# Routing ahead of the first attention, late constants ahead of the first pack, expert groups one step earlier and the packs two steps later in SyncE's queue

## The chip, the cores and the metric

One NeuronCore of a Trainium2 chip runs the kernel. The metric is device time in microseconds. The engines are TensorE (PE; its weight loads are shown as PEld), VectorE (DVE), ScalarE (ACT), GpSimd (POOL) and SyncE (SP), which only issues DMAs here. Each runs its own program in the order in which it is written, and waits on semaphores.

## The reference, cut to what matters

Two layers work on `x` of 4 sequences of 512 tokens, width 128. Each layer adds attention times a gate, and the gate is the SiLU of a mixture of experts.

```python
x = L0_attn_x                                  # (4, 512, 128)
xn = _layernorm(x)
s = _L0_attn_ref(xn, ...)                      # 16 heads of 8, window 64, fitness per head and token
logits = xn @ gate_w + gate_b                  # L0_ffn: 8 experts
_, topk_idx = jax.lax.top_k(logits, 2)
e_star = jnp.max(topk_idx, axis=-1)            # one expert for a token
h = jax.nn.gelu(xn @ w1[e] + b1[e], approximate=False); y = h @ w2[e] + b2[e]
x = x + s * _silu(2 * y)
xn = _layernorm(x)
s = _L1_attn_ref(xn, ...)                      # layernorm, blended windows, out projection, MLP of 512
g = _silu(_L1_ffn_ref(xn, ...))                # argmax of 8 experts, relu
x = x + s * g
```

## The kernel before, in words

**Periods and steps.** After a prologue, every engine's program runs over ten periods of eleven steps; `at(p, k)` is step k of period p, written (p, k) below. In period p, steps 0 to 7, stand the first pass of attention (`scores0`, `tanh`, `reduce0`) of layer 0's sequence p - 1, and in steps 3 to 10 the second pass (`logits0`, `exp`, `weigh0`) of sequence p - 2. So periods 1 to 4 hold the first passes of sequences 0 to 3. Steps 8, 9 and 10 finish the fitness (`inverse_sum`, `turn_fitness`, `spread_fitness`, `fit_q`). Layer 1 follows in the same way from period 5 on. Projections of the next sequence stand in between: `project0` in steps 0 and 1, `mean_square` and `values0` in step 2, `rms_inverse` in step 3, `normalise` of q and of k in steps 4 and 5.

**Packs.** q and k are split by VectorE into three bf16 parts (`split`), and a pack of 12 DMAs of 64 KB lays the parts out for the scores: `pack0(b, 0)` for q and `pack0(b, 1)` for k of sequence b (line 298). For sequence 0 k is packed by GpSimd's queue, everything else by SyncE's. `pack_fit` (6 small DMAs and 12 of 64 KB) does the same for the second pass.

**Experts.** Each token goes to one expert. Routing on VectorE is `keep_gates`, `pick_expert`, `tile_experts` (which expert a tile of 128 sorted tokens belongs to) and `positions`; TensorE's `count_routes` stands between. GpSimd then scatters `xn` by `pos` into `sorted_x` with 16 indirect DMAs (`scatter`). 24 tiles are worked in 12 groups of two a layer. `GROUP_AT` gives the step of each group: in that step `pe_turn`, `act_turn`, `pe_up`, `vec_bias` and `act_hidden`, in the next `pe_down`, `act_out` and `pool_bias`. `pe_turn` stands first in its step on TensorE, ahead of that step's scores, and waits for the group's loads. SyncE waits at the step in `FIRST_LOADS` for the experts' numbers and for the scatter, then loads groups 0 and 1 (two expert blocks `wblock` of 578 KB and one `xg` of 128 KB each). Two steps after a group's step it waits for the group's result, stores it, and loads the group after next (`ex.store`, `ex.load`). There are two sets of buffers. After the last group GpSimd gathers the rows back (`gather`), and `join` adds them at `JOIN_AT`.

**Constants.** The blob `third` (layer 1's weights, 913.5 KB) and the blob `edges` (352 KB) are read by `fold_biases` and `out_bias` on TensorE, `keep_folded` and `keep_out_bias` on VectorE, and the scaling of three weight blocks on GpSimd (line 1517).

Of the kernel before, what the change touches and what calls it, by code (L numbers as in the profile page):

```python
# [14 lines left out]
B, T = 4, 512  # L15
# [31 lines left out]
def at(p, k):  # L47

    return STEPS * p + k


GROUP_AT = [at(1, 7), at(1, 9), at(2, 0), at(2, 2), at(2, 4), at(2, 6), at(2, 8), at(2, 10), at(3, 1), at(3, 3), at(3, 5), at(3, 7),
            at(7, 2), at(7, 4), at(7, 6), at(7, 8), at(7, 10), at(8, 1), at(8, 3), at(8, 5), at(8, 7), at(8, 9), at(9, 0), at(9, 2)]
GROUP = {s: g for g, s in enumerate(GROUP_AT)}
FIRST_LOADS = {at(1, 6): 0, at(7, 0): 1}
JOIN_AT = [at(4, 2), at(4, 8), at(5, 4), at(6, 2)]
JOIN = {s: c for c, s in enumerate(JOIN_AT)}
PROJECT_AT = [at(4, 5), at(5, 1), at(6, 0), at(7, 0)]
# [41 lines left out]
def block_kernel(nc, a, out, dbg):  # L100
    with ExitStack() as ctx:
# [291 lines left out]
        ex = Experts()  # L393
# [61 lines left out]
        def tensor_program(te):  # L455
# [192 lines left out]
            def out_bias():  # L648
                te.wait_ge(g1.folded, 1)
                misc.take(te, g1.bo, 1)  # L650
                te.matmul(M[:, 0:D], fold[:, 2:3].broadcast_to([P, P]), W["L1_wo"], start=True, stop=True).then_inc(g1.fold, 1)
# [130 lines left out]
            turn_norm(0, 3)  # L782
            gates(0, 2)
            gates(0, 3)
            for p in PERIODS:
                b0, b1, c = p - 1, p - 5, p - 7
                for k in range(STEPS):
# [25 lines left out]
                        project_out(g1, 1, b1 - 1, 0)  # L813
                    if 0 <= b1 - 2 < B and k < 3:
                        project_out(g1, 1, b1 - 2, 1 + k)
                    if s == at(1, 0):
                        fold_biases()
                    if s == at(1, 1):
                        out_bias()
                        count_routes(0)  # L820
                    if 1 <= b0 + 1 < B:
                        if k < 2:
                            project0(b0 + 1, k)
# [56 lines left out]
        def scalar_program(ac):  # L880
# [103 lines left out]
            for p in PERIODS:  # L984
                b0, b1, c = p - 1, p - 5, p - 7
                for k in range(STEPS):
                    s, u = at(p, k), k - 3
                    if s in GROUP:
                        ex.act_turn(ac, GROUP[s])
                    if 0 <= b0 - 1 < B and u >= 0:  # L990
                        exp(f, 0, b0 - 1, u)
                    if 0 <= b1 - 1 < B and u >= 0:
                        exp(g1, 1, b1 - 1, u)
                    if 0 <= b0 < B and k < NU:
                        tanh(b0, k)
                    if 1 <= b0 + 1 < B:
                        if k < 2:
                            keep_in0(b0 + 1, k)
                        if k == 3:
                            root_of(b0 + 1)  # L1000
                    for n in range(B):
                        if s == JOIN_AT[n]:
                            join_tanh(0, n)
                        if s == JOIN_AT[n] + 2:
                            keep_turned(1, n)
                        if s - PROJECT_AT[n] in (0, 1):
                            keep_in1(n, s - PROJECT_AT[n])
                    if 0 <= b1 < B and k in (2, 4):
                        keep_values1(b1, k // 2 - 1)
                    if s in GROUP:  # L1010
                        ex.act_hidden(ac, GROUP[s])
                    if 0 <= c < B:
                        if k == 5:
                            mlp_keep_turned(c)
                        if k in (6, 7):
                            mlp_hidden(c, k - 6)
                    if 0 <= b0 - 1 < B:
                        if u in (3, 5, 7):
                            keep_head(f, b0 - 1, u // 2 - 1)
                        if u in (2, 4, 6):  # L1020
                            keep_context(f, b0 - 1, u // 2 - 1)
                    if 0 <= b1 - 1 < B:
                        if u in (5, 7):
                            keep_head(g1, b1 - 1, u // 2 - 2)
                        if u in (2, 4, 6):
                            keep_context(g1, b1 - 1, u // 2 - 1)
                    if 0 <= b0 - 2 < B and k == 0:
                        keep_head(f, b0 - 2, 3)
                    if 0 <= b1 - 2 < B and k in (0, 1):
                        keep_head(g1, b1 - 2, 2 + k)  # L1030
                    if s - 1 in GROUP:
                        ex.act_out(ac, GROUP[s - 1])
                    if s in LAST_JOIN:
                        join_tanh(1, LAST_JOIN[s])
                    if k == STEPS - 1:
                        if 0 <= b0 - 1 < B:
                            keep_context(f, b0 - 1, NT - 1)
                        if 0 <= b1 - 1 < B:
                            keep_context(g1, b1 - 1, NT - 1)


        def vector_program(dv):
# [320 lines left out]
            rms_inverse(0)  # L1363
            normalise(0, 0)
            normalise(0, 1)
            for p in PERIODS:
                b0, b1, c = p - 1, p - 5, p - 7
                for k in range(STEPS):
# [18 lines left out]
                        keep_out1(b1 - 1, 0)  # L1387
                    if 0 <= b1 - 2 < B and k < 3:
                        keep_out1(b1 - 2, 1 + k)
                    if s == at(1, 0):  # L1390
                        keep_gates(0)
                        pick_expert(0)
                        keep_folded()
                    if s == at(1, 1):
                        keep_out_bias()
                        got = tile_experts(0)
                    if s == at(1, 2):
                        positions(got)
                    if 1 <= b0 + 1 < B:
                        if k == 2:  # L1400
                            mean_square(b0 + 1)
# [45 lines left out]
        def gpsimd_program(po):  # L1447
# [62 lines left out]
            for h in range(2):  # L1510
                po.dma_start(sorted_x[h * (NXT // 2) * P:(h + 1) * (NXT // 2) * P, :].rearrange("(n p) d -> p n d", p=P),
                             moe[:, 0:NXT // 2 * D].rearrange("p (n d) -> p n d", d=D)).then_inc(filled, 16)
            pack(po, K0[0], kh, K_TERMS, f.kpart, 0, f.kld0)
            po.wait_ge(g1.folded, 1)
            ln = W["L1_ln"]
            for w_, z in ((W["L1_wqk"], 0), (W["L1_wv"], 0), (W["L1_mw1"], 2)):
                nc.gpsimd.tensor_scalar(w_, w_, ln[:, z:z + 1], None, ALU.mult).then_inc(g1.scaled, 1)
            po.wait_ge(filled, 32)
            scatter(0)
            for p in PERIODS:  # L1520
                c = p - 7
                for k in range(STEPS):
# [21 lines left out]
        def sync_program(sp):  # L1544
# [57 lines left out]
            for kp in K0[0:3]:  # L1602
                for par in range(2):
                    sp.dma_start(kp[64 * par + SPLIT:64 * par + SPLIT + 3, :, :], a["ones3"].bitcast(BF16)).then_inc(ones_in, 16)
            pack0(0, 0)
            load_blob("third")
            load_blob("edges")
            for p in PERIODS:
                b0, b1, c = p - 1, p - 5, p - 7
                for k in range(STEPS):  # L1610
                    s = at(p, k)
                    if 1 <= b0 + 1 < B and k in (4, 5):
                        pack0(b0 + 1, k - 4)
                    for n in range(B):
                        if s - PROJECT_AT[n] in (1, 2):
                            pack1(n, s - PROJECT_AT[n] - 1)
# [10 lines left out]
                    if s - 2 in GROUP:  # L1627
                        g = GROUP[s - 2]
                        ex.store(sp, g)
                        if g % NG + 2 < NG:  # L1630
                            ex.load(sp, g + 2)
                    if 0 <= b0 < B and k == 10:
                        pack_fit(b0)
                    if 0 <= b1 < B and k == 10:
# [141 lines left out]
```

## Time and profile before

| | |
|---|---|
| runs shown | 788.07 us median of 3, 779.06 to 792.73 |
| profiled execution | 788.81 us |
| its span in the trace | 786.2 us |
| mean granted clock of TensorE | 0.708 of full speed |
| PE busy | 506.5 us (64%) |
| DVE, ACT, POOL busy | 330.4, 259.5, 125.7 us |
| DMA | 63.57 MB, mean 81 GB/s |

The profile is one execution. "Idle before" of a row, in brackets, is how long the engine stood still ahead of it and what ended that. A row that merges several instructions gives the start of the first. The chain of work that ended last is followed back from the end.

### The profile page before, as it was taken

The page shows a single profiled execution, that of the slowest core. Times are in us where ns is not written, and L with a number is a line of the kernel's source. Part 1 is how long each engine was busy: PE and PEld are TensorE (multiplying, and loading weights), DVE is VectorE, ACT ScalarE, POOL GpSimd, SP SyncE. Part 2 cuts the span into 40 slices and gives each one's busy share as a digit, 9 for nine tenths or more (in the row PEclk, how much of TensorE's full clock was granted, in tenths as well). Part 3 has the DMA queues.
Part 4 walks back from the last instruction along what each step waited for, and adds up shares of the span by engine and source line. Part 5 has one row for each costly group of instructions (what it writes and reads, how often), then busy time and mean ns, then how long its engine had stood idle before and what let it go on. Part 6 is the DMA issues. An engine that isn't in the chain of part 4 may idle for free.

```text
span 786.2 us, 16301 instructions
## 1 busy us (share of the span) xinstructions
PE 506.5 (64%) x6899; PEld 370.1 (47%) x6904; DVE 330.4 (42%) x760; ACT 259.5 (33%) x349; POOL 125.7 (16%) x142
## 2 busy tenths in 40 slices
PE   4326306565786762868577858868998889806835
PEld 2323205354554541644344535646687668703633
DVE  6235805345352371368856376334224431201141
ACT  3002302343552442425314233114532562305212
POOL 5302600000000000071111110611000100062000
PEclk9555557867795776667656756559788998866657
DMA  7720382704555127040545130155133523210010
GB/s 215 109 54 8 81 178 79 188 1 117 115 150 113 49 54 134 8 90 9 67 63 71 18 69 16 53 177 138 64 112 105 167 77 86 81 48 15 2 40 14
DMA packets 49552, 63.57 MB, mean 81 GB/s; under 512 B 9396, under 2 KB 41012, under 8 KB 49460
## 3 DMA queue, kind: packets, MB, share of 16 engines
q1 hardware_dynamic: 46440, 55.97, 30.6%
q0 software_dynamic: 3040, 6.56, 3.4%
q8 instruction: 54, 0.88, 0.5%
q14 instruction: 18, 0.15, 0.1%
HBM read 38.33 MB, written 8.26 MB: 59 GB/s over the span
## 4 chain that ended last, share of the span: by engine, by line
PE 36%; DVE 20%; SPq 12%; issue 11%; DMA 9%; ACT 7%; POOL 5%; ACTq 0%; DVEq 0%; POOLq 0%
SPq L298 9%; DMA xg<-sorted_x 6%; PE ps_turn L357 4%; PE ps_turn L348 3%; DVE tsum L1201 3%; PE ps_proj L616 2%; PE ps_proj L767 2%; PE ps_score L696 2%; PE ps_score L759 2%; DVE gm L1198 2%; POOL moe L1466 2%; ACT pT L907 2%; POOL sorted_x L1460 2%; PE ps_proj L741 2%; DMA qT<-xs 2%
## 5 line engine op out<-in xcount | busy, mean ns | idle before, releaser
L1198 DVE TENSOR_REDUCE gm<-ps_score 128x8 f32<-128x1024 f32 x32 | 39.1, 1222 | 132.0 <-ACT pT L907 132.0
L391 POOL TENSOR_TENSOR ys<-ys,wblock 128x256 f32<-128x256 f32 x24 | 17.4, 726 | 381.2 <-ACT ys L376 381.2
L916 ACT ACTIVATE pT<-ps_score 128x1024 f32<-128x1024 f32 x64 | 65.6, 1025 | 30.7 <-PE ps_score L724 16.4
L357 PE MATMUL ps_turn<-wblock,xn 128*128 128x128 f32 x384 | 62.6, 330 | 6.7 <-ACT xn L370 6.7
L1291 DVE TENSOR_REDUCE gm<-ps_score 128x16 f32<-128x1024 f32 x32 | 39.1, 1221 | 66.0 <-PE ps_score L696 66.0
L357 PEld LDWEIGHTS ps_turn<-wblock,xn 128*128 128x128 f32 x384 | 58.4, 240 | 11.4 <-ACT xn L370 9.7
L348 PE MATMUL ps_turn<-xgT,wblock 128*128 128x128 f32 x384 | 61.8, 328 | 0.6 <-ACT xgT L365 0.6
L348 PEld LDWEIGHTS ps_turn<-xgT,wblock 128*128 128x128 f32 x384 | 58.5, 240 | 3.9 <-issue 2.4
L340 PE MATMUL ps_turn<-first,xg 128*128 128x128 f32 x48 | 11.6, 331 | 68.8 <-DMA xg<-sorted_x 68.8
L370 ACT ACTIVATE xn<-xn 128x1024 f32<-128x1024 f32 x24 | 25.4, 1057 | 89.7 <-DVE xn L384 89.7
L907 ACT ACTIVATE pT<-ps_score 128x1024 f32<-128x1024 f32 x32 | 32.7, 1021 | 47.0 <-PE ps_score L553 46.3
L340 PEld LDWEIGHTS ps_turn<-first,xg 128*128 128x128 f32 x48 | 6.6, 166 | 70.4 <-DMA xg<-sorted_x 70.3
L1460 POOL DMA_INDIRECT sorted_x<-xn,pos x32 | 31.5, 985 | 45.9 <-DVE pos L1153 36.8
L1201 DVE TENSOR_REDUCE tsum<-pT 128x8 f32<-128x1024 f32 x32 | 38.7, 1209 | 0.0
L384 DVE TENSOR_TENSOR xn<-ps_turn,wblock 128x512 f32<-128x512 f32 x48 | 31.9, 684 | 15.6 <-PE ps_turn L348 15.2
L616 PE MATMUL ps_proj<-first,ctxT 128*128 128x128 f32 x128 | 27.4, 350 | 17.0 <-ACT ctxT L925 17.0
L1310 DVE RECIPROCAL wtot<-ps_proj 128x32 f32<-128x32 f32 x16 | 5.7, 357 | 76.3 <-PE ps_proj L616 76.3
L1466 POOL DMA_INDIRECT moe<-sorted_y,pos x32 | 30.4, 951 | 14.3 <-issue 9.1
L741 PE MATMUL ps_proj<-pT,v 128*18 128x64 f32 x1024 | 26.3, 255 | 9.5 <-DVE xsT L1314 8.3
L365 ACT ACTIVATE xgT<-ps_turn 128x256 f32<-128x256 f32 x24 | 9.2, 382 | 68.5 <-PE ps_turn L340 68.4
L934 ACT ACTIVATE headT<-ps_proj 128x128 f32<-128x128 f32 x32 | 8.8, 273 | 65.9 <-PE ps_proj L630 38.0
L925 ACT ACTIVATE ctxT<-ps_proj 128x512 f32<-128x512 f32 x32 | 19.1, 596 | 32.0 <-PE ps_proj L741 20.7
(294 smaller groups left out, 1013.5 us busy)
## 6 DMA issues: line engine op xcount, KB each, us to landing
wblock<-in_L_we SPq DMA_DIRECT2D x48, 578.0 KB, 4.4
qT<-xs SPq DMA_DIRECT2D x48, 64.0 KB
xg<-sorted_x SPq DMA_DIRECT2D x24, 128.0 KB, 5.7
sorted_y<-ys SPq DMA_DIRECT2D x24, 128.0 KB, 1.9
q2raw<-xn SPq DMA_DIRECT2D x48, 64.0 KB
eq<-xs SPq DMA_DIRECT2D x36, 64.0 KB
ek<-xl SPq DMA_DIRECT2D x36, 64.0 KB
sorted_x<-moe POOLq DMA_DIRECT2D x2, 768.0 KB, 6.3
```

What stands on the lines that cost most here:

```text
L298: eng.dma_start(dst[r:r + HD, :, :], parts[64 * par:64 * par + 64, s, :]).then_inc(loaded, 16)
L348: ins = te.matmul(bank[:, c * P:(c + 1) * P], w1[:, 2 * (g % 2) + n, c * P:(c + 1) * P], xgT[:, n, :], start=True, stop=True)
L357: ins = te.matmul(EX[:, n * P:(n + 1) * P], hT[:, n, c * P:(c + 1) * P], w2[:, 2 * (g % 2) + n, c * D:(c + 1) * D], start=(c == 0), stop=( ...
L616: ins = te.transpose(CT[:, j * P:(j + 1) * P], ctxT[:, j * P:(j + 1) * P], ident)
L741: ins = te.matmul(o, v[:, b % 2, m, 18 * h:18 * h + 18], pT[:, n % 2, 64 * h:64 * h + 64], start=True, stop=True)
L907: nc.scalar.activation(th[:, n % 2, :], SLOT[PLACE["p1", 0, b, n]], ACT.Tanh, scale=0.5).then_inc(f.th, 1)
L916: nc.scalar.activation(pT[:, n % 2, :], SLOT[PLACE["p2", L, b, u]], ACT.Exp).then_inc(s.p, 1)
L1198: nc.vector.tensor_reduce(gmx[b % 2][:, t, :].rearrange("p (a r) -> p a r", a=2)[:, :, 4 * hf:4 * hf + 4], SLOT[PLACE["p1", 0, b, n]].rear ...
L1201: nc.vector.tensor_reduce(tsum[:, t, :].rearrange("p (a r) -> p a r", a=2)[:, :, 4 * hf:4 * hf + 4], th[:, n % 2, :].rearrange("p (a j k) ...
L1291: nc.vector.tensor_reduce(gm[:, b % 2, :].rearrange("p (a m r) -> p a m r", a=2, m=NU)[:, :, m, :], SLOT[PLACE["p1", 1, b, m]].rearrange(" ...
L1460: po.indirect_dma_start(out=sorted_x, out_offset=bass.IndirectOffsetOnAxis(ap=pos[:, t:t + 1], axis=0), in_=xn[:, t * D:(t + 1) * D], in_o ...
L1466: po.indirect_dma_start(out=moe[:, t * D:(t + 1) * D], out_offset=None, in_=sorted_y, in_offset=bass.IndirectOffsetOnAxis(ap=pos[:, t:t + ...
```

## The change

It has six parts.

1. The routing of layer 0 and the work on layer 1's biases stand in the prologue of TensorE and VectorE, ahead of period 1, instead of in steps (1, 0) to (1, 2).
2. SyncE issues `third` and `edges` ahead of the first pack instead of behind it.
3. GpSimd scatters ahead of scaling layer 1's weights instead of behind it.
4. SyncE's first expert loads stand at (1, 2) instead of (1, 6), and the 12 groups of layer 0 stand one step earlier ((1, 6) to (3, 6) instead of (1, 7) to (3, 7)), with their stores and later loads. Layer 1's groups keep their steps.
5. `pack0(b, .)` of sequences 1 to 3 stands in steps 6 and 7 on SyncE, behind stores and loads of the step, instead of in steps 4 and 5 ahead of them.
6. ScalarE's `act_hidden` stands behind `mlp_hidden`, `keep_head` and `keep_context` of its step instead of ahead of them, in both layers.

```diff
-GROUP_AT = [at(1, 7), at(1, 9), at(2, 0), at(2, 2), at(2, 4), at(2, 6), at(2, 8), at(2, 10), at(3, 1), at(3, 3), at(3, 5), at(3, 7),
+GROUP_AT = [at(1, 6), at(1, 8), at(1, 10), at(2, 1), at(2, 3), at(2, 5), at(2, 7), at(2, 9), at(3, 0), at(3, 2), at(3, 4), at(3, 6),
-FIRST_LOADS = {at(1, 6): 0, at(7, 0): 1}
+FIRST_LOADS = {at(1, 2): 0, at(7, 0): 1}
...
             gates(0, 3)
+            fold_biases()
+            count_routes(0)
+            out_bias()
...
             normalise(0, 1)
+            keep_gates(0)
+            pick_expert(0)
+            keep_folded()
+            got = tile_experts(0)
+            positions(got)
+            keep_out_bias()
...
+            po.wait_ge(filled, 32)
+            scatter(0)
             po.wait_ge(g1.folded, 1)
...
-            po.wait_ge(filled, 32)
-            scatter(0)
...
-            pack0(0, 0)
             load_blob("third")
             load_blob("edges")
+            pack0(0, 0)
...
-                    if 1 <= b0 + 1 < B and k in (4, 5):
-                        pack0(b0 + 1, k - 4)
...
+                    if 1 <= b0 + 1 < B and k in (6, 7):
+                        pack0(b0 + 1, k - 6)
```

SyncE's queue from the last early constant to the third group's loads. `qT<-xs` is `pack0(0, 0)`, `eq<-xs` and `ek<-xl` are `pack0(1, 0)` and `pack0(1, 1)`, `wblock` and `xg` are a group's loads, `sorted_y<-ys` is a store. Before:

```order
L1604 DMA v<-in_ones 3x4096 x2
L298 DMA qT<-xs 8x8x512 x12
L1547 DMA third<-in_third 128x1827
L1547 DMA edges<-in_edges 128x1408
L298 DMA eq<-xs 8x8x512 x12
L298 DMA ek<-xl 8x8x512 x12
L325 TENSOR_LOAD expert
L325 ISA x2
L326 ISA
L326 DMA wblock<-in_L_we 128x1156
```

And of the change:

```order
L1599 DMA v<-in_ones 3x4096 x2
L1542 DMA third<-in_third 128x1827
L1542 DMA edges<-in_edges 128x1408
L298 DMA qT<-xs 8x8x512 x12
L325 TENSOR_LOAD expert
L325 ISA x2
L326 ISA
L326 DMA wblock<-in_L_we 128x1156
```

The two constants stand ahead of the first pack. The loads of groups 0 and 1 stand directly behind it, and the 24 DMAs of sequence 1's packs stand behind those loads.

TensorE around the steps (1, 5) to (1, 10). `xg` is `pe_turn`, `xgT` is `pe_up`, `wblock,xn` is `pe_down`, line 553 the scores, 559, 564 and 570 the fitness of sequence 0:

```order
 L523 MATMUL ps_proj<-rmsn,spread 128x128 x4
+L340 MATMUL ps_turn<-first,xg 128x128 x2
 L541 MATMUL ps_score<-masks 128x512 x2
 L553 MATMUL ps_score<-kT,qT 64x128 x16
-L340 MATMUL ps_turn<-first,xg 128x128 x2
+L348 MATMUL ps_turn<-xgT,wblock 128x128 x8
 L541 MATMUL ps_score<-masks 128x512 x2
 L553 MATMUL ps_score<-kT,qT 64x128 x16
-L348 MATMUL ps_turn<-xgT,wblock 128x128 x8
+L357 MATMUL ps_turn<-wblock,xn 128x128 x8
+L340 MATMUL ps_turn<-first,xg 128x128 x2
 L559 MATMUL ps_proj<-inv,ones 128x64 x2
```

The turn of group 0, which waits for the first loads, stood ahead of the last scores of sequence 0 and now stands ahead of the last but one. Up to the fitness there is one `pe_down` and one `pe_turn` more than before.

## Rows read from the trace of the kernel before

**Rows 1.** Timeline of 0 to 90 us: start, duration, engine, line, operation, idle

```profile
7.52 0.70 SPq L1604 DMA_DIRECT2D v<-in_ones  x2
...
21.92 7.97 SPq L298 DMA_DIRECT2D qT<-xs  x12
...
24.21 3.42 PE L474 MATMUL ps_proj<-first,xnT 128*128 128x8 f32 x16
...
25.23 6.73 POOL L298 DMA_DIRECT2D kT<-xl  x12 [9.68 <-DVE xl L302]
...
29.94 0.55 SPq L1547 DMA_DIRECT2D third<-in_third  x1
...
47.38 0.14 PEld L539 LDWEIGHTS ps_score<-masks 128*128 128x128 bf16 x2 [19.85 <-issue]
...
52.60 0.28 DVE L1098 TENSOR_TENSOR gate<-ps_proj,second 128x128 f32<-128x128 f32 x1
...
57.82 0.15 DVE L1273 TENSOR_SCALAR fold<-fold 128x1 f32<-128x1 f32 x1
```

**Rows 2.** DMA issues up to 60 us: KB each, median us to landing

```profile
third<-in_third SPq DMA_DIRECT2D x1, 913.5 KB, 17.2
kT<-xl POOLq DMA_DIRECT2D x12, 64.0 KB, 6.9
```

**Rows 3.** Busy time by stretch: start:end, length, engines, PEclk, DMA share, GB/s

```profile
35.00:40.00 5.00, 0.00 (x0) 0.00 (x0) 0.00 (x0) 0.00 (x0) 0.00 (x0) 0.50 1.08 118
```

**Rows 4.** Timeline of VectorE, 63 to 160 us: routing, and period 2's first reduce

```profile
65.07 0.28 DVE L1277 TENSOR_TENSOR bout<-ps_proj,third 128x128 f32<-128x128 f32 x1
...
70.14 0.18 DVE L1143 TENSOR_SCALAR expert<-expertf 128x24 int32<-128x24 f32 x1
...
72.48 0.16 DVE L1147 TENSOR_SCALAR tiles<-last 128x8 f32<-128x8 f32 x1
...
73.97 0.17 DVE L1153 CAST pos<-posf 128x16 int32<-128x16 f32 x1
...
140.54 1.23 DVE L1198 TENSOR_REDUCE gm<-ps_score 128x8 f32<-128x1024 f32 x1 [4.73 <-ACT pT L907]
```

**Rows 5.** Timeline of GpSimd: first and last of the 16 scatters

```profile
75.01 1.12 POOL L1460 DMA_INDIRECT sorted_x<-xn,pos  x1 [13.86 <-DVE pos L1153]
...
94.52 0.97 POOL L1460 DMA_INDIRECT sorted_x<-xn,pos  x1 [0.30 <-issue]
```

**Rows 6.** Chain of work, 505 to 545 us: layer 1's last scatter to its landing

```profile
514.21 2.23 DMA sorted_x<-xn,pos
```

**Rows 7.** Timeline of SyncE's queue, 88 to 112, then 180 to 205, then 280 to 308

```profile
96.12 7.83 SPq L298 DMA_DIRECT2D ek<-xl  x12
...
106.95 0.43 SPq L327 DMA_DIRECT2D xg<-sorted_x  x1
...
181.29 8.12 SPq L298 DMA_DIRECT2D qT<-xs  x12
...
294.42 8.23 SPq L298 DMA_DIRECT2D kT<-xl  x12
```

**Rows 8.** Timeline of TensorE: turns of groups 0, 3, 5 and 11, downs of 0 and 1

```profile
116.06 0.69 PE L340 MATMUL ps_turn<-first,xg 128*128 128x128 f32 x2 [25.90 <-DMA xg<-sorted_x]
...
124.73 3.78 PE L357 MATMUL ps_turn<-wblock,xn 128*128 128x128 f32 x16 [1.79 <-ACT xn L370]
...
133.50 2.05 PE L357 MATMUL ps_turn<-wblock,xn 128*128 128x128 f32 x16 [0.79 <-ACT xn L370]
...
154.52 0.69 PE L340 MATMUL ps_turn<-first,xg 128*128 128x128 f32 x2 [7.24 <-DMA xg<-sorted_x]
...
200.50 0.69 PE L340 MATMUL ps_turn<-first,xg 128*128 128x128 f32 x2 [12.99 <-DMA xg<-sorted_x]
...
314.41 0.69 PE L340 MATMUL ps_turn<-first,xg 128*128 128x128 f32 x2 [12.35 <-DMA xg<-sorted_x]
```

**Rows 9.** The tile xg over the whole span: its 24 loads, issue to landing

```profile
DMA to landing us min/median/max: 5.3/5.7/9.1
```

More of the change, by code:

```diff
@@ L815, in tensor_program @@
                         project_out(g1, 1, b1 - 2, 1 + k)
[L816 to L820, printed above, removed]
                     if 1 <= b0 + 1 < B:
@@ L1009, in scalar_program @@
                         keep_values1(b1, k // 2 - 1)
-                    if s in GROUP:
-                        ex.act_hidden(ac, GROUP[s])
                     if 0 <= c < B:
@@ L1026, in scalar_program @@
                             keep_context(g1, b1 - 1, u // 2 - 1)
+                    if s in GROUP:
+                        ex.act_hidden(ac, GROUP[s])
                     if 0 <= b0 - 2 < B and k == 0:
@@ L1389, in vector_program @@
                         keep_out1(b1 - 2, 1 + k)
[L1390 to L1398, printed above, removed]
                     if 1 <= b0 + 1 < B:
```

## The prediction, made before the changed kernel was run

> **What bounds the kernel now.** No engine is full: TensorE, the busiest, is busy 64% of the span. So I read what TensorE waits for. I began with the chain of work that ended last, which names SyncE's pack issues (line 298) and the landing of `xg` among its largest shares, and then went through the timeline of the first 330 us. Four things stand out.
>
> First, nothing computes between the prologue and the first scores. TensorE's gate matmuls end at 27.6, SyncE issues the q pack from 21.92 and GpSimd the k pack from 25.23 to 31.96, and the scores begin at 47.38 after 19.85 us of idling [rows 1]. In that hole the DMA engines are full (share 1.08) [rows 3]: `third` is issued at 29.94 [rows 1] and takes 17.2 us to land, beside pack DMAs of 6.9 [rows 2].
>
> Second, VectorE's routing then stands between the reduces of steps 0 to 2. Its pieces run 52.60 to 57.97 [rows 1], 65.07 to 70.32 and 72.48 to 74.14 [rows 4], together 5.4 + 5.3 + 1.7 = 12.3 us.
>
> Third, the first expert group is late. `pos` is there at 74.1 [rows 4], the 16 scatters go from 75.01 to 95.5 [rows 5], SyncE is busy with the k pack of sequence 1 until 103.95, issues `xg` at 106.95 [rows 7], and TensorE, which stopped at 90.2, goes on at 116.06 after 25.90 us [rows 8]. The whole kernel stands in those 25.90.
>
> Fourth, three later turns wait too: 7.24, 12.99 and 12.35 us [rows 8]. Each is a load that SyncE could issue only behind pack DMAs of 8 us (181.29 for 8.12, 294.42 for 8.23) [rows 7], while loads land in 5.3 to 9.1 us [rows 9].
>
> **The change, part by part.** *Routing ahead of attention.* It can begin when the gates are there, 27.6 [rows 1], and VectorE would idle there anyway. Work of 12.3 us less 0.5 for `bout`, which comes behind `positions`, plus 1 for TensorE's `count_routes` in between (an estimate, two matmuls and a hand-over each way) ends at 27.6 + 12.8 = 40.4. `fold_biases` needs `third`. It is issued at 8.2, and even with the 17.2 us that it took under load it lands at 25.4, before 27.6 [rows 1, 2]. So its wait costs nothing; without that cover every microsecond would hit the scores and the routing behind it.
>
> *The first scores.* The last k DMA is issued at 31.4, and with 6.9 us [rows 1, 2] lands at 38.3, against 47.3 now; it can be no earlier than its issue at 31.4, and no later than now. TensorE then needs what it needed from 47.38 to 90.2, 42.8 us, less the 12.3 us of routing, so 30.5 [rows 1, 4, 8]. It reaches step (1, 6) at 69, or 78 with no gain from the pack.
>
> *First group.* From `pos` at 40.4 GpSimd needs 1.0 to begin and 20.5 for 16 scatters (75.01 to 95.5) [rows 4, 5]: 61.9. The only landing of a last scatter that a row shows is 2.2 [rows 6]: 64.1. SyncE's queue holds nothing else now, since the 24 pack DMAs stand behind the loads. From the end of its pack to the issue of `xg` were 3.0 us [rows 7]: 67.1. Landing took 116.06 - 106.95 = 9.1, the largest of the 24 [rows 7 to 9]: 76.2. So TensorE takes up group 0 at 76.2 instead of 116.06, **39.9 us** earlier. The first scores are off this path by 7 us (69 against 76.2), and cost or give nothing beyond it.
>
> A smaller landing is possible. The Trainium skill, DMA: Bandwidth & Descriptors, section "Issuing engines are not separate DMA queues", says that transfers of all issuing engines interleave on the same 16 DMA engines, so the 9.1 us held a share for the k pack's tail, and with the packs behind the loads the landing should be nearer the 5.7 median; by it the sum would be 3.4 us better. The trace agrees as far as the first pack goes, where `third` from SyncE's queue and GpSimd's pack were in flight together. I keep the 9.1.
>
> *The packs of sequence 1* are issued behind both groups' loads, at 64.1 + 6.5 (an estimate from two groups at 3.0 each and a gap), so 70.6 to 86.4 by two packs of 7.9 [rows 7], landed by 93. Their first user, period 2's first score, comes some 2 us before its reduce. That reduce stands 140.54 - 116.06 = 24.5 us behind group 0's turn [rows 4, 8], and by the extra `pe_down` of 3.8 (below) 28.3 in the new order: at 104.5, so the score at 102. The packs are hidden by 9. Behind them stand the store of group 0 and the load of group 2, so `xg` of group 2 lands at about 95, and in the new order its turn stands ahead of `spread_fitness`.
>
> *Groups one step earlier.* Period 1 gets one group more and period 2 one less. Its `pe_down` costs 3.8 us at the lower clock [rows 8] in the one and saves as much in the other: zero.
>
> *Later waits.* At (2, 1) group 3's load is issued ahead of the 12 us of `pack_fit`; of the 7.24 I leave 2.0 and count **5.2**. In steps 6 and 7 the q and k packs start when SyncE has just finished a load and has nothing to do until the next group's result, about two steps on; an 8 us pack fits. I count the **13.0** and the **12.4** [rows 8] as gone. Lower end nothing, upper end all 32.6.
>
> *ScalarE's `act_hidden`* moves behind copies of under 1 us each that TensorE waits for. Nothing in the rows prices that; it can give or take one copy a group. I take zero.
>
> *What comes back.* A new order makes new waits. Two places are in sight: group 2's turn at (1, 10), behind 16 us of packs, and group 4's at (2, 3), whose load now stands behind `pack_fit`. I allow one median landing, 5.7 [rows 9], and 3.9 for the other, a third of `pack_fit`'s 12: **9.6 us**.
>
> Sum: -39.9 - 5.2 - 13.0 - 12.4 + 9.6 = -60.9. Against the profiled execution's 788.8 us (its span of 786.2 and 2.6 around it) that is 727.9. It is 0.7 above the median of 788.07, so the same holds for that: **728 us**. Nothing after period 3 depends on absolute time, so the gain should reach the end.
>
> **The rivals.** *(A) The later waits stay.* Group loads may be late because result, store and load take too long, not because of packs. For it: group 3's load at (2, 2) waited 7.24 with a store in front; against it: in both large waits pack DMAs of 8 us directly precede the load. Then only 39.9 less 9.6 is left, or 39.9 without new waits: 749 to 758.
>
> *(B) Better than forecast.* No new wait and the landing of 5.7: 788.8 - 70.5 - 3.4 = 715. A shorter wait also leaves TensorE at its higher clock: the `pe_down` behind the long wait took 3.78 us and the next 2.05 [rows 8], a difference of 1.7 that comes on top for each of four waits: down to 708. The Trainium skill, TensorE: Matmul & The Clock Gate, section "Part 1: The HAM clock gate", says that an idle array falls to 1.2 GHz; the trace agrees, with a granted clock of 0.50 in the empty stretch from 35 to 40.
>
> *(C) The change doesn't do what it says.* The routing is early, but the scatter or the loads are not, since something else in GpSimd's or SyncE's queue holds them, such as the zero fill of `sorted_x` ahead of the scatter. Against it: nothing in SyncE's queue but a wait. If the first group comes only at 104 + 9, the gain is small: 775 to 795.
>
> *(D) Slower.* One mechanism: `pe_turn` stands first in its step, so each late load now stops TensorE for the scores too. 11 turns follow group 0's. If each waits on average 61 / 11 = 5.5 us more than now, the gain is gone; from (61 + 16) / 11 = 7.0 us it is slower by over 2%, 805. The median landing alone, 5.7, is of that size, which speaks for it; that only four of the twelve turns of layer 0 waited over 5 us before speaks against.
>
> **How the numbers follow.** Forecast (715 to 745) 0.58, A 0.22, B below 715 0.08, C 0.08, D 0.04. The forecast's own end of 745 is the sum with half of the later waits left. Leaving out 0.2 in all, mostly C, D and half of B, the range is 708 to 760. 2% is 15.8 us, about what a measurement of this kernel tells from no change, since its three runs spread by 13.7. Faster by more than that holds the forecast, A and B, and a part of C: 0.89. Same: 0.08. Slower: 0.03.
>
> **What would show it.** Right: first scores before 42, `pos` near 40, the scatters from 41 to 62, group 0's turn at 74 to 78, first reduce of period 2 near 104.5 (140.54 now), no turn in periods 2 and 3 idle for more than 6 us. Wrong: scatters that start late, a load of `xg` issued behind a pack and a turn waiting over 8 us for it, or a wait for packs at the head of period 2, 3 or 4. If the period lengths of layer 1 change by more than a few microseconds, `act_hidden`'s place counted, and I have mis-sized it.

## The result, and the profile after

| | before | changed |
|---|---|---|
| median of 10 runs, us | 788.4 (779.1 to 793.5) | 697.4 (693.7 to 700.1) |
| profiled execution, us | 788.8 | 702.4 |
| its span, us | 786.2 | 700.6 |
| PE busy, us | 506.5 | 498.6 |
| mean granted clock of TensorE | 0.708 | 0.734 |

The ratio is 0.887, with an interval of 0.884 to 0.891: 91 us faster by the medians, 89 by the ratio. Here and below, medians are of all runs, while ratios and their intervals leave out runs in the slower state, over 1.5% above the fastest of the same kernel. I had forecast 728 and a range of 708 to 760, so the direction was right and the size too small.

The page of the changed kernel: busy shares, TensorE and its granted clock by slices, and the chain of work that ended last.

```profile
PE 498.6 (71%) x6899; PEld 363.8 (52%) x6904; DVE 330.7 (47%) x760; ACT 259.6 (37%) x349; POOL 125.3 (18%) x142
...
PE   4745677777677887857877678689978997318835
...
PEclk9566897898757855665567665598998999756657
...
PE 32%; issue 24%; DVE 18%; POOL 8%; DMA 7%; ACT 5%; SPq 5%; POOLq 0%; ACTq 0%; DVEq 0%
```

That chain in the kernel before:

```profile
PE 36%; DVE 20%; SPq 12%; issue 11%; DMA 9%; ACT 7%; POOL 5%; ACTq 0%; DVEq 0%; POOLq 0%
```

The same work is busy for nearly the same time; what went is mostly TensorE's idling. Of the 85.6 us between the two spans, 7.9 are less busy time of TensorE for the same 6899 instructions, at a mean granted clock of 0.734 instead of 0.708. SyncE's queue had 12% of the chain before and has 5% of it now.

The timeline of the changed kernel, 25 to 75 us, answers to [rows 1, 4, 5].

```profile
27.60 0.29 DVE L1096 TENSOR_TENSOR gate<-ps_proj,second 128x128 f32<-128x128 f32 x1 [0.82 <-PE ps_proj L474]
...
40.09 0.17 DVE L1151 CAST pos<-posf 128x16 int32<-128x16 f32 x1
...
41.13 1.08 POOL L1455 DMA_INDIRECT sorted_x<-xn,pos  x1 [9.27 <-DVE pos L1151]
...
42.97 0.14 PEld L539 LDWEIGHTS ps_score<-masks 128*128 128x128 bf16 x2 [9.03 <-DMA qT<-xs]
...
60.20 0.96 POOL L1455 DMA_INDIRECT sorted_x<-xn,pos  x1 [0.30 <-issue]
...
63.52 1.49 SPq L326 DMA_DIRECT2D wblock<-in_L_we  x2
```

Routing fills the hole in which VectorE had nothing to do. `pos` is there at 40.3 instead of 74.1, and the scatters run from 41.1 to 61.2 instead of from 75.0 to 95.5.

The DMA issues of its first 60 us (KB each, median us to landing), to set beside [rows 2]:

```profile
third<-in_third SPq DMA_DIRECT2D x1, 913.5 KB, 10.5
...
kT<-xl POOLq DMA_DIRECT2D x12, 64.0 KB, 6.1
```

`third` is issued at 7.85 in this execution, lands at 18.4, well ahead of its user at 27.4.

SyncE's queue, 72 to 110 us, and TensorE's turns of groups 0, 2 and 7 with the first down, to set beside [rows 7, 8]:

```profile
76.42 8.27 SPq L298 DMA_DIRECT2D ek<-xl  x12
84.89 0.39 SPq L333 DMA_DIRECT2D sorted_y<-ys  x1
86.35 1.66 SPq L326 DMA_DIRECT2D wblock<-in_L_we  x2
88.05 0.44 SPq L327 DMA_DIRECT2D xg<-sorted_x  x1
```

```profile
70.39 0.44 PE L340 MATMUL ps_turn<-first,xg 128*128 128x128 f32 x2 [1.19 <-DMA xg<-sorted_x]
...
79.85 3.78 PE L357 MATMUL ps_turn<-wblock,xn 128*128 128x128 f32 x16 [5.66 <-ACT xn L370]
...
93.25 0.44 PE L340 MATMUL ps_turn<-first,xg 128*128 128x128 f32 x2 [2.31 <-DMA xg<-sorted_x]
...
163.52 0.44 PE L340 MATMUL ps_turn<-first,xg 128*128 128x128 f32 x2 [2.26 <-DMA xg<-sorted_x]
```

Group 0's turn waits 1.19 us instead of 25.90. In periods 2 and 3 no turn waits over 2.3, where 7.24, 12.99 and 12.35 stood. Between the first scores and period 5 TensorE's longest wait is now 5.66 us, at group 0's down, and it waits there for a GELU and not for a load.

Where the time went can be read off the first reduce of each period on VectorE. The lead is the start before less the start after, from one profiled execution of each kernel.

| point | before | changed | lead |
|---|---|---|---|
| group 0's turn | 116.1 | 70.4 | 45.7 |
| period 2, first reduce | 140.5 | 101.1 | 39.4 |
| period 3 | 235.8 | 179.4 | 56.4 |
| period 4 | 340.0 | 264.3 | 75.7 |
| period 5 | 401.9 | 327.4 | 74.6 |
| period 7 | 509.0 | 434.5 | 74.6 |
| period 8 | 595.6 | 513.2 | 82.4 |
| end of span | 786.2 | 700.6 | 85.6 |

The lead is won in three places: ahead of group 0, in periods 2 and 3, and from period 7 on. From group 0's turn to period 2 it shrinks by 6.3, as the new order has one `pe_down` and one `pe_turn` more there. Periods 4 to 6 hold no expert group, and there it neither grows nor shrinks by more than about a microsecond.

### The profile page after: what moved, and what is told of

It reads as the page before. It is cut to its first block, busy times and chain, and to the rows that moved or that the text cites. A ratio compares the mean times of both kernels' runs of the same rounds, so it can differ in the third digit from the quotient of the medians.

```text
span 700.6 us, 16301 instructions
## 1 busy us (share of the span) xinstructions
PE 498.6 (71%) x6899; PEld 363.8 (52%) x6904; DVE 330.7 (47%) x760; ACT 259.6 (37%) x349; POOL 125.3 (18%) x142
## 4 chain that ended last, share of the span: by engine, by line
PE 32%; issue 24%; DVE 18%; POOL 8%; DMA 7%; ACT 5%; SPq 5%; POOLq 0%; ACTq 0%; DVEq 0%
DMA xg<-sorted_x 5%; POOL sorted_x L1455 4%; PE ps_turn L348 3%; PE ps_turn L357 3%; PE ps_proj L609 2%; PE ps_proj L616 2%; POOL moe L1461 2%; SPq L298 2%; PE ps_score L759 2%; PE ps_proj L767 2%; PE ps_score L696 2%; DVE tsum L1199 2%; DVE gm L1196 2%; PE ps_proj L741 1%; PE ps_proj L658 1%
## 5 line engine op out<-in xcount | busy, mean ns | idle before, releaser
L357 PE MATMUL ps_turn<-wblock,xn 128*128 128x128 f32 x384 | 61.9, 328 | 11.6 <-ACT xn L370 11.6
L357 PEld LDWEIGHTS ps_turn<-wblock,xn 128*128 128x128 f32 x384 | 58.1, 239 | 17.1 <-ACT xn L370 15.3
L348 PE MATMUL ps_turn<-xgT,wblock 128*128 128x128 f32 x384 | 59.5, 320 | 0.2 <-ACT xgT L365 0.2
L348 PEld LDWEIGHTS ps_turn<-xgT,wblock 128*128 128x128 f32 x384 | 56.1, 231 | 3.1 <-issue 2.0
L609 PE MATMUL ps_proj<-pT,v 128*32 128x256 f32 x256 | 28.4, 520 | 11.8 <-DVE head L1254 11.7
L1461 POOL DMA_INDIRECT moe<-sorted_y,pos x32 | 30.7, 961 | 24.6 <-DMA sorted_y<-ys 15.5
L741 PEld LDWEIGHTS ps_proj<-pT,v 128*18 128x18 f32 x1024 | 19.2, 113 | 19.8 <-issue 14.8
L750 PE MATMUL ps_proj<-first,sqq 128*128 128x128 f32 x16 | 3.9, 393 | 32.8 <-DVE sqq L1340 32.8
```

Source lines behind the costliest of these rows:

```text
L348: ins = te.matmul(bank[:, c * P:(c + 1) * P], w1[:, 2 * (g % 2) + n, c * P:(c + 1) * P], xgT[:, n, :], start=True, stop=True)
L357: ins = te.matmul(EX[:, n * P:(n + 1) * P], hT[:, n, c * P:(c + 1) * P], w2[:, 2 * (g % 2) + n, c * D:(c + 1) * D], start=(c == 0), stop=( ...
L609: ins = te.matmul(o, v0[b % 2][:, u, 32 * g:32 * g + 32], pT[:, n % 2, par * 512 + hf * 256:par * 512 + hf * 256 + 256], start=True, stop= ...
L741: ins = te.matmul(o, v[:, b % 2, m, 18 * h:18 * h + 18], pT[:, n % 2, 64 * h:64 * h + 64], start=True, stop=True)
L1461: po.indirect_dma_start(out=moe[:, t * D:(t + 1) * D], out_offset=None, in_=sorted_y, in_offset=bass.IndirectOffsetOnAxis(ap=pos[:, t:t + ...
```

## The experiments

Each kernel is timed beside the kernel before. Medians are in us.

### Putting act_hidden back, moving it alone, and back for layer 0 alone

```diff
@@ the changed kernel, scalar_program (e1_hidden_back)
                     if 0 <= b1 < B and k in (2, 4):
                         keep_values1(b1, k // 2 - 1)
+                    if s in GROUP:
+                        ex.act_hidden(ac, GROUP[s])
...
-                    if s in GROUP:
-                        ex.act_hidden(ac, GROUP[s])
                     if 0 <= b0 - 2 < B and k == 0:
```

> The changed kernel with only ScalarE's act_hidden put back ahead of the copies (part 6 undone). Theory: the 10 us that periods 7 to 10 gained beyond the 75 us already gained at period 4 come from act_hidden's place, since nothing else of layer 1 was changed; so this kernel takes 697 + 10 = 707 us, and its lead over the kernel before at the first reduce of period 8 is about 74 to 75 us instead of 82. Rival: the 10 us come from a shifted phase between loads and steps, not from act_hidden; then it stays at 697. If act_hidden also carried part of the gain of layer 0, it is above 710.

Measured 712.8 (707.6 to 714.2), ratio 0.906 (0.897 to 0.914), 15.4 slower than the changed kernel. The lead is 72.0 at period 4, 74.0 at period 7 and 73.9 at period 8: it no longer grows in period 7, and ends at 76.5. So all of the growth at period 8, 8 us, is `act_hidden`'s place. The other kernels agree: from the first reduce of period 7 to that of period 8, the four that have `act_hidden` ahead of the copies in layer 1 (the kernel before and three of the experiments) take 82.1 to 86.7 us, the ten that have it behind them 77.5 to 81.5.

What the edit does to the order shows on ScalarE. The end of period 7, before the change and then in the changed kernel:

```profile
592.03 1.06 ACT L370 ACTIVATE xn<-xn 128x1024 f32<-128x1024 f32 x1 [3.63 <-DVE xn L384]
592.99 0.26 ACT L934 ACTIVATE headT<-ps_proj 128x128 f32<-128x128 f32 x1
```

```profile
509.74 0.28 ACT L932 ACTIVATE headT<-ps_proj 128x128 f32<-128x128 f32 x1 [2.68 <-PE ps_proj L630]
509.91 1.05 ACT L370 ACTIVATE xn<-xn 128x1024 f32<-128x1024 f32 x1
```

Line 370 is `act_hidden`. Before, ScalarE waited 3.63 us for VectorE and then ran the activation, with the copy to `headT` queued behind it; TensorE's `project_out` waits for that copy. Now the copy runs when its own input is there, and the activation starts 0.17 us behind it, without a wait. These rows show the order and not the price: the input of that copy (line 630) was ready at 592.61, so it was held up for only 0.4 us.

The copy that TensorE waited for most is another one, to `ctxT` (`keep_context`, read by line 616). Period 2 of e1_hidden_back, two rows of ScalarE and one of TensorE:

```profile
147.28 1.06 ACT L370 ACTIVATE xn<-xn 128x1024 f32<-128x1024 f32 x1 [7.46 <-DVE xn L384]
148.25 0.58 ACT L923 ACTIVATE ctxT<-ps_proj 128x512 f32<-128x512 f32 x1
148.88 1.12 PE L616 MATMUL ps_proj<-first,ctxT 128*128 128x128 f32 x4 [6.36 <-ACT ctxT L923]
```

The same three in the changed kernel:

```profile
140.37 0.60 ACT L923 ACTIVATE ctxT<-ps_proj 128x512 f32<-128x512 f32 x1 [3.44 <-PE ps_proj L609]
145.63 1.06 ACT L370 ACTIVATE xn<-xn 128x1024 f32<-128x1024 f32 x1 [3.36 <-DVE xn L384]
141.02 0.66 PE L616 MATMUL ps_proj<-first,ctxT 128*128 128x128 f32 x4 [0.16 <-ACT ctxT L923]
```

The copy stood behind an activation that waited 7.46 us for VectorE, and TensorE stood for 6.36 of them; now it stands for 0.16. Over the whole span TensorE's waits for `ctxT` sum to 17.0 us before, 20.1 in e1_hidden_back and 5.3 in the changed kernel. For `headT` they are 4.6, 7.5 and 4.1. Not all of this is gained, since TensorE waits 3.87 us for VectorE soon after, at 146.23.

In period 7 of layer 1 waits are only half of it. In the stretch between the two first reduces TensorE is busy for 71.2 us and idle for 15.5 in e1_hidden_back, at a granted clock of 0.76, and busy for 67.0 and idle for 11.7 in the changed kernel, at 0.81, with the same number of instructions. What links the shorter idling to the higher clock, no run isolates.

```diff
@@ the kernel before, scalar_program (e5_hidden_alone)
-                    if s in GROUP:
-                        ex.act_hidden(ac, GROUP[s])
...
+                    if s in GROUP:
+                        ex.act_hidden(ac, GROUP[s])
                     if 0 <= b0 - 2 < B and k == 0:
```

> The kernel before with only act_hidden moved behind the copies (part 6 alone). Theory: its gain is that a copy to headT, which TensorE's out projection waits for, no longer stands behind a GELU that waits for VectorE. That is independent of the waits for loads, so here too periods 7 to 10 shorten by 9 to 11 us, and the total is 788 - 9 to 15 = 773 to 779. Rival: in a kernel with long load waits the slack swallows it: 785 to 789.

Measured 775.5 (771.8 to 778.5), ratio 0.979 (0.970 to 0.988). By the ratio that is 16 us less, with an interval of 9 to 24; the profiled spans differ by 10.8. In the trace the lead is -4.5 at period 7, 4.5 at period 8 and 10.8 at the end. The edit gains in layer 1 with or without the waits for loads. The -4.5 ahead of it is within what two executions of one kernel differ by (below).

```diff
@@ the changed kernel, scalar_program (e6_hidden_l1_only)
                         keep_values1(b1, k // 2 - 1)
+                    if s in GROUP and GROUP[s] < NG:
+                        ex.act_hidden(ac, GROUP[s])
...
-                    if s in GROUP:
+                    if s in GROUP and GROUP[s] >= NG:
                         ex.act_hidden(ac, GROUP[s])
```

> The changed kernel with act_hidden put back for the groups of layer 0 alone. Theory: putting it back in both layers cost 15.4 us of median, and 8 us of it by the first reduce of period 8 lie in layer 1, 1 to 3 us in layer 0; so this one stands near the changed kernel: 697 to 701. Rival: most of it is layer 0's: 705 or more.

Measured 702.2 (699.4 to 705.9), between the two expectations, ratio 0.889 (0.881 to 0.897). The lead is 72.7 at period 4 and 81.2 at period 8. So some 10 us of the 15 come from layer 1. Layer 0 has a share too, since TensorE's waits for `ctxT` are back at 17.6 us in this kernel, against 5.3, but how much of the time that is can't be told: 5 us by the medians, 1 by the ratios.

### Putting the packs back, and moving them alone

```diff
@@ the changed kernel, sync_program (e2_packs_back)
+                    if 1 <= b0 + 1 < B and k in (4, 5):
+                        pack0(b0 + 1, k - 4)
                     for n in range(B):
...
-                    if 1 <= b0 + 1 < B and k in (6, 7):
-                        pack0(b0 + 1, k - 6)
```

> The changed kernel with only the packs of sequences 1 to 3 put back to steps 4 and 5 (part 5 undone). Theory: loads for period 2's and period 3's groups fall behind pack DMAs again and the two waits of 13.0 and 12.4 us return, less what an earlier group hides: 697 + 15 to 25 = 712 to 722. Rival: with the groups one step earlier the packs do no harm wherever they stand: 697 to 700.

Measured 721.8 (716.4 to 725.6), ratio 0.917 (0.908 to 0.927): 24.4 slower than the changed kernel (23.5 by the ratios), at the upper end of the theory. The rival falls. SyncE's queue in period 2 of this kernel, and the two turns that wait:

```profile
139.13 7.86 SPq L298 DMA_DIRECT2D qT<-xs  x12
147.10 8.66 SPq L298 DMA_DIRECT2D v<-xl  x12
155.80 0.45 SPq L333 DMA_DIRECT2D sorted_y<-ys  x1
...
158.83 0.44 SPq L327 DMA_DIRECT2D xg<-sorted_x  x1
```

```profile
167.66 0.69 PE L340 MATMUL ps_turn<-first,xg 128*128 128x128 f32 x2 [15.30 <-DMA xg<-sorted_x]
...
252.46 0.69 PE L340 MATMUL ps_turn<-first,xg 128*128 128x128 f32 x2 [13.10 <-DMA xg<-sorted_x]
```

Both packs stand in a row, 16.5 us of issuing, and the load behind them is issued at 158.83 and used at 167.66. Two long waits are back, 15.3 at group 6 and 13.1 at group 11, where 13.0 at group 5 and 12.4 at group 11 stood before.

```diff
@@ the kernel before, sync_program (e9_packs_alone)
-                    if 1 <= b0 + 1 < B and k in (4, 5):
-                        pack0(b0 + 1, k - 4)
...
+                    if 1 <= b0 + 1 < B and k in (6, 7):
+                        pack0(b0 + 1, k - 6)
                     if 0 <= b0 < B and k == 10:
                         pack_fit(b0)
```

> The kernel before with only the packs of sequences 1 to 3 moved to steps 6 and 7, behind the step's stores and loads (part 5 alone; routing, groups, first loads and act_hidden as before). Theory: the first expert loads no longer stand behind the k pack, so xg is issued at about 101 instead of 107, and the waits of 13.0 and 12.4 us go if the loads two steps later do not fall behind the moved packs: 788 - 6 - 25 = 757, 770 if one of the two comes back. Rival: with the groups on their old steps the loads at (2, 6) and (3, 5) still meet a pack and nothing is gained: 785 or more.

Measured 758.7 (752.2 to 763.5), ratio 0.965 (0.957 to 0.973): moving six packs alone gives 31 us by the medians, 28 by the ratio. SyncE's queue and TensorE's turns of groups 0 and 7:

```profile
99.39 0.44 SPq L327 DMA_DIRECT2D xg<-sorted_x  x1
...
102.79 8.05 SPq L298 DMA_DIRECT2D eq<-xs  x12
```

```profile
105.04 0.69 PE L340 MATMUL ps_turn<-first,xg 128*128 128x128 f32 x2 [14.05 <-DMA xg<-sorted_x]
...
208.78 0.69 PE L340 MATMUL ps_turn<-first,xg 128*128 128x128 f32 x2 [4.29 <-DMA xg<-sorted_x]
```

Group 0's turn comes 11.0 us earlier and not 6. Its `xg` is issued 7.6 earlier (99.39 against 106.95) and lands in 5.65 us instead of 9.1, with no pack issued just ahead of it. The Trainium skill, DMA: Bandwidth & Descriptors, section "Issuing engines are not separate DMA queues", says that transfers interleave on the same 16 DMA engines whichever engine started them. These two landings agree with it; what packs cost a load is less plain than one pair makes it look (last section). Group 5, which waited 12.99 us before, doesn't wait here, and group 7 waits 4.29.

### The routing alone

The kernel before, with parts 1 to 3 of the change only.

```diff
@@ the changed kernel (e4_routing_alone)
-GROUP_AT = [at(1, 6), at(1, 8), at(1, 10), at(2, 1), at(2, 3), at(2, 5), at(2, 7), at(2, 9), at(3, 0), at(3, 2), at(3, 4), at(3, 6),
+GROUP_AT = [at(1, 7), at(1, 9), at(2, 0), at(2, 2), at(2, 4), at(2, 6), at(2, 8), at(2, 10), at(3, 1), at(3, 3), at(3, 5), at(3, 7),
-FIRST_LOADS = {at(1, 2): 0, at(7, 0): 1}
+FIRST_LOADS = {at(1, 6): 0, at(7, 0): 1}
...
+                    if 1 <= b0 + 1 < B and k in (4, 5):
+                        pack0(b0 + 1, k - 4)
...
-                    if 1 <= b0 + 1 < B and k in (6, 7):
-                        pack0(b0 + 1, k - 6)
```

(and `act_hidden` as in e1_hidden_back)

> The kernel before with only parts 1 to 3 (routing and biases in the prologue, late constants ahead of the first pack, scatter ahead of scaling); SyncE's order from period 1 on, the groups' steps and act_hidden as before. Theory: sequence 1's k pack (two packs of 7.9 us from about 65) now ends at 81 ahead of the first expert load, so group 0's turn comes at about 92 instead of 116, 24 us earlier, and the later waits of 7, 13 and 12 us stay: 788 - 24 = 764. Rival: the routing's place alone brings most of the gain, 740 or less.

Measured 768.9 (765.3 to 770.2), ratio 0.979 (0.971 to 0.986), 19 us faster by the medians and 17 by the ratio, where the theory had 24. Its turns of groups 0, 5 and 11:

```profile
99.73 0.69 PE L340 MATMUL ps_turn<-first,xg 128*128 128x128 f32 x2 [28.85 <-DMA xg<-sorted_x]
...
183.83 0.69 PE L340 MATMUL ps_turn<-first,xg 128*128 128x128 f32 x2 [12.68 <-DMA xg<-sorted_x]
...
296.31 0.69 PE L340 MATMUL ps_turn<-first,xg 128*128 128x128 f32 x2 [11.37 <-DMA xg<-sorted_x]
```

`pos` is 33 us earlier, but the turn only 16, and TensorE idles even longer ahead of it, 28.85 us: the first load still stands behind sequence 1's packs. The packs end at 84.7 and not at 81, and `xg` is issued at 87.65 and takes 12.0 us to land, against a median of 5.6 in that kernel. So the turn is at 99.7 and not at the 92 expected. The later waits are unchanged. So early routing pays only half without the loads ahead of the packs. Together they bring the turn to 70.4, where alone they bring it to 99.7 and 105.0.

### The groups one step later again

```diff
@@ the changed kernel (e3_groups_back)
-GROUP_AT = [at(1, 6), at(1, 8), at(1, 10), at(2, 1), at(2, 3), at(2, 5), at(2, 7), at(2, 9), at(3, 0), at(3, 2), at(3, 4), at(3, 6),
+GROUP_AT = [at(1, 7), at(1, 9), at(2, 0), at(2, 2), at(2, 4), at(2, 6), at(2, 8), at(2, 10), at(3, 1), at(3, 3), at(3, 5), at(3, 7),
```

> The changed kernel with only the twelve groups of layer 0 put back one step later (their first loads still at (1, 2)). Theory: group work is moved and not saved, loads have the same two steps, so the cost is small: 697 to 706. Rival: the step fixes which loads fall behind a pack (parity of the steps against 6 and 7 and against the pack for the fitness at 10), and waits of 7 to 13 us return: 710 to 725.

Measured 705.7 (703.7 to 708.9), ratio 0.897 (0.890 to 0.904), 8.3 slower (7 by the ratios), at the end of the theory and short of the rival. Its turns of groups 3 and 7:

```profile
113.40 0.69 PE L340 MATMUL ps_turn<-first,xg 128*128 128x128 f32 x2 [6.84 <-DMA xg<-sorted_x]
...
178.16 0.69 PE L340 MATMUL ps_turn<-first,xg 128*128 128x128 f32 x2 [5.92 <-DMA xg<-sorted_x]
```

The group work itself is moved and not saved, but which load falls behind a pack depends on the step: the two waits that came back sum to 12.8 us. The rival had the mechanism, at about half its price.

### The constants late, the scatter late

```diff
@@ the changed kernel, sync_program (e7_consts_late)
-            load_blob("third")
-            load_blob("edges")
             pack0(0, 0)
+            load_blob("third")
+            load_blob("edges")
@@ the changed kernel, gpsimd_program (e8_scatter_late)
-            po.wait_ge(filled, 32)
-            scatter(0)
             po.wait_ge(g1.folded, 1)
...
+            po.wait_ge(filled, 32)
+            scatter(0)
```

> The changed kernel with third and edges again behind the first pack on SyncE (part 2 undone). The biases are still folded on TensorE ahead of the first scores, and VectorE keeps them ahead of tile_experts. Theory: third lands at 47 as before, so pos comes at about 57 instead of 40.3 and group 0's turn 15 to 17 us later: 697 + 15 = 712 to 715. Rival: the slack before group 0 takes part of it: 700 to 706.

> The changed kernel with the scatter again behind the scaling of three weight blocks on GpSimd (part 3 undone). Theory: fold is kept at 33.0, GpSimd scales for 3.1 us from there and is done before pos comes at 40.3, so nothing changes: 697 within 2. Rival: the scaling delays the scatter by its own 3 us and the kernel by as much: 700 to 701.

With the constants late 715.5 (712.9 to 726.3), ratio 0.902 (0.892 to 0.911): 18 slower than the changed kernel by the medians, 11 by the ratios. TensorE's first fold and VectorE's `pos` in that kernel:

```profile
48.43 1.02 PE L642 MATMUL ps_proj<-third 128*128 128x1 f32 x4 [19.56 <-DMA third<-in_third]
```

```profile
58.92 0.17 DVE L1151 CAST pos<-posf 128x16 int32<-128x16 f32 x1
```

The fold waits 19.56 us for `third` and `pos` comes 18.8 late, and most of it reaches the end (the profiled span is 14.5 longer). The order of the constants is what makes the early routing possible.

With the scatter late 698.2 (690.1 to 701.8), ratio 0.875 (0.865 to 0.885): no loss, as the theory had it. GpSimd in that kernel:

```profile
33.34 3.06 POOL L1512 TENSOR_SCALAR third<-third 128x256 f32<-128x256 f32 x3 [1.30 <-DVE fold L1271]
41.95 1.12 POOL L1455 DMA_INDIRECT sorted_x<-xn,pos  x1 [5.55 <-DVE pos L1151]
```

The scaling is done at 36.4 and GpSimd waits 5.55 us for `pos` all the same. Part 3 of the change is worth nothing once part 1 is made.

### Two attempts at the rest, and the changed kernel again

e10_k_by_gpsimd gives the k packs of sequences 1 to 3 to GpSimd's queue, e12_bias_early puts `vec_bias` of layer 0 ahead of `normalise` and the fitness.

```diff
@@ the changed kernel (e10_k_by_gpsimd), sync_program and gpsimd_program
-                    if 1 <= b0 + 1 < B and k in (6, 7):
-                        pack0(b0 + 1, k - 6)
+                    if 1 <= b0 + 1 < B and k == 6:
+                        pack0(sp, b0 + 1, 0)
...
+                    if 1 <= p < B and k == 6:
+                        pack0(po, p, 1)
@@ the changed kernel (e12_bias_early), vector_program
-                        if k in (4, 5):
-                            normalise(b0 + 1, k - 4)
+                    if s in GROUP and GROUP[s] < NG:
+                        ex.vec_bias(dv, GROUP[s])
+                    if 1 <= b0 + 1 < B and k in (4, 5):
+                        normalise(b0 + 1, k - 4)
```

> The changed kernel with the k packs of sequences 1 to 3 issued by GpSimd's queue instead of SyncE's, as that of sequence 0 is. Theory: the store and load behind each k pack on SyncE are free 8 us earlier, and the two waits of about 2.3 us at the turns of groups 2 and 6 go: 693 to 696. Rival: the waits that are left hang on the results of the groups and not on the queue, or GpSimd's bias behind its pack delays the stores: 697 to 702.

> The changed kernel itself, unchanged, beside the one above, so that the two can be compared on one chip: 697 within its spread of 694 to 700.

> The changed kernel with VectorE's vec_bias of layer 0's groups ahead of normalise and of the fitness pieces of its step instead of last in it. Theory: what is left of the loads' waits hangs on when a group's result is there, as the run with GpSimd's k packs showed (its store of group 0 waited until 85.05 with SyncE free), so an earlier bias brings the store, the next load and the turn forward: 690 to 695, and shorter waits at the turns of groups 2 and 6. Rival: the normalise and fitness pieces that it now precedes are on the same path, and it is a trade: 695 to 702.

| | median | ratio to before (interval) | profiled span |
|---|---|---|---|
| e10_k_by_gpsimd | 696.9 | 0.886 (0.880 to 0.892) | 693.1 |
| e11_changed_again | 694.6 | 0.881 (0.875 to 0.887) | 686.5 |
| e12_bias_early | 696.5 | 0.884 (0.877 to 0.891) | 691.2 |

None differs from the changed kernel by more than the intervals, so no version that beats it was found. In e10 the queue is free early, and the store does not come earlier:

```profile
71.87 5.21 SPq L298 DMA_DIRECT2D eq<-xs  x8
85.05 0.39 SPq L333 DMA_DIRECT2D sorted_y<-ys  x1
```

The store of group 0 is issued at 85.05, against 84.89 in the changed kernel. It waits for the result, and GpSimd's k pack is not in its way. In e12 group 2's turn waits 1.39 us instead of 2.31 and group 7's no longer, and the time is the same. That the pieces which `vec_bias` now precedes are on the same path was the rival and would explain it; no run shows it by itself.

## Why the prediction was wrong

The terms of the sum, against one profiled execution of each kernel:

| term | forecast | measured |
|---|---|---|
| up to group 0's turn | -39.9 | -45.7 |
| periods 1 to 3 behind it (-30.6 for waits, +9.6 for new ones) | -21.0 | -30.0 |
| layer 1 (`act_hidden`'s place) | 0 | -9.9 |
| sum | -60.9 | -85.6 |

The measured column is of one execution, and its two lower parts are soft: in e11_changed_again, the same kernel, they are -38.0 and -15.9, with -45.8 for the first.

**Routing ahead of attention** was right: 27.6 to 40.3, forecast 27.6 to 40.4, and its cover, `third`, landed at 18.4. The late constants showed what the cover is worth: 11 to 18 us.

**The first scores** came at 43.0, not at 38.3 as I had it: I had given the last k DMA the median landing of 6.9 us, but the slowest k DMA took 11.6 us, as it had taken 15.9 before (31.4 to 47.3). The profile names a q DMA as the end of TensorE's wait, so one of those landed as late. The range of 31.4 to 47.3 held it. They are off the path as forecast, but barely: TensorE was at group 0's turn 1.19 us ahead of its load.

**First group** was mis-sized by 5.8 us. The `xg` issue came at 65.06 against 67.1 forecast, and its landing took 5.3 us against 9.1. I kept the row of before although the packs that stood ahead of it were being moved away; the median landing that I had named beside it would have brought me to within 2.4 us.

**What comes back** was the first of the two steps that failed. I allowed 9.6 us, 5.7 at (1, 10) and 3.9 at (2, 3). At (1, 10) the turn waits 2.31 us, and at (2, 3) it doesn't wait; 2.26 us came at (2, 9), where I had none. That is 4.6 us, half of what I allowed. The terms for the waits that go were of the right kind: putting the packs back cost 24.4 us, and moving them alone gave about 30, so rival A, that the waits stay, falls. The loads were late because packs stood before them. That 5.2 + 13.0 + 12.4 = 30.6 comes so near the measured 30.0 is in part luck, since some waits did come back, and the waits for `ctxT` that went in layer 0 are in the 30.0 as well.

**Groups one step earlier**, at zero beside the 5.2 for group 3, cost 7 to 8 us when undone: 6.84 us of wait came back at group 3 and 5.92 at group 7.

**ScalarE's `act_hidden`** was the second. I took zero because no row priced it. A row did bear on it: the activation's wait for VectorE, which the page of before sums over the 24 groups (line 370, 89.7 us idle). Everything queued behind it on ScalarE waits as well, the copy to `ctxT` above all. The edit is worth 15.4 us put back in the changed kernel and 16 alone, of which some 10 lie in layer 1. I had counted the length of the copies and not the length of the wait in front of them.

**Rival B**, better than forecast, is what happened; I gave it 0.08 and a floor of 708. The median is 11 us below that floor, and the term for `act_hidden`, which B lacked too, is of that size. The 1.7 us that B gave to the clock behind each wait is not seen where I took it from: group 0's `pe_down` still took 3.78 us. TensorE's busy time did fall by 7.9 us in all. Rivals C and D fall: the scatter was not held up, and no turn of layer 0 waited for more than 2.31 us.

Of the signs that I had named, `pos` and the scatters came as forecast. The first scores were 1 us past theirs, group 0's turn at 70.4 came ahead of 74 to 78, the first reduce of period 2 at 101.1 ahead of 104.5, and period 7 told, as I had said it might, that `act_hidden`'s place counted.

The 5 us between the 85.6 of the spans and the 91 of the medians are the profiled execution's own: it took 702.4, and the median is 697.4.

## What to carry to other kernels

In a queue that issues in order, ask of each transfer who waits for what stands behind it. A pack that nobody needs for two steps must not stand ahead of a load that stops TensorE in the next: six such packs cost about 30 us here, and early routing alone paid half because of them. The same question goes for an in-order compute engine: an activation that waits for another engine makes everything behind it wait, however short the pieces are, and what that costs is asked of the engine that needs those pieces. And when a transfer's neighbours are moved away, don't price it by the row in which they stood ahead of it.

## What was not expected of the hardware

Two executions of the same changed kernel differ by 14 us in their spans, 700.6 and 686.5, with the same instructions. The granted clock is 0.734 in the one and 0.747 in the other, and TensorE is busy for 498.6 and 486.7 us. By period 4 the second is already 8.1 us ahead (256.2 against 264.3). Which of the two causes the other, a short wait more or the lower clock behind it, the runs don't tell. For the reader it means that differences of single traces below 10 us at one point are not to be read as an edit's.

A load of 128 KB that was issued 3.0 us behind two packs of 64 KB DMAs landed in 9.1 us before [rows 7, 8] and in 12.0 us in e4_routing_alone. With no pack just ahead of it, it landed in 5.3 us in the changed kernel and in 5.65 in e9_packs_alone. But group 2's load of the changed kernel, issued 3.4 us behind two packs, landed in 5.2. What tells the cases apart is how much the DMA engines still moved: 131 GB/s at a busy share of 1.12 from 88 to 92 us in e4_routing_alone, 317 GB/s at 0.91 from 88 to 91 us in the changed kernel. Why the packs still filled the engines in the one and not in the other stays open.
